# Queries, keys and values of the first attentions are made inside the attention's own loop, one batch at a time

## The edit

`attention_operands` is gone. `attention` itself takes 256 tokens of one batch at a time through normalisation, turning, projection, splitting, store and load: batches 0, 1 and 2 before the loop, batch n/2 + 3 while the half batches n and n + 1 are being worked on. The projections share PSUM bank 5 for that (banks 3 and 4 too before the loop), and row scores keep two banks, 0 and 1. The values' bias goes through Wo in `setup` and is added as a row to the residual; heads lie in another order, so that a batch's rows are stored with 6 DMAs of all 128 partitions and loaded with 4. The q and k parts of one batch are 128 x 512 f32, as many elements as before in total. Splitting runs on GpSimd in the loop (in the causal case its first two operations run on ScalarE and VectorE). GpSimd's copy of values (L611) goes.

```diff
@@ constants @@
-PART_Q = [0, 1, 2, 0, 1, 0]
-PART_K = [0, 0, 0, 1, 1, 2]
-SPLIT_ROWS = D * len(PART_Q)
-SHIFT_ROW = 96
+PART_Q = [0, 0, 0, 1, 1, 2]
+PART_K = [0, 1, 2, 0, 1, 0]
...
-        rope[h * D:(h + 1) * D, h * D:(h + 1) * D] = rot.T @ perm
+        rope[h * D:(h + 1) * D, h::H] = rot.T @ perm
...
@@ setup @@
+                pe.wait_ge(s["turn"], 1)
+                t.matmul(ps[:, 6, 0:P], turn, raw["f_Wo"], start=True, stop=True)
+                t.matmul(ps[:, 7, 0:P], turn, raw["a_Wo"], start=True, stop=True).then_inc(s["pe"], 1)
+                pe.wait_ge(s["v_rows"], 1)
+                t.matmul(ps[:, 4, 0:P], f_bv, raw["f_Wo"], start=True, stop=True)
+                t.matmul(ps[:, 5, 0:P], a_bv, raw["a_Wo"], start=True, stop=True).then_inc(s["rows"], 1)
...
@@ attention_operands is removed; attention @@
-def attention_operands(nc, m, name, weights, biases, v_bias, dram, twice):
+FIRST = (slice(0, 6), slice(6, TILES))
...
+def attention(nc, m, name, weights, biases, row, Wo, dram, causal, twice):
...
     OH = 8
     PAIRS = OH // 2
     NO = 2 * B
     HEADS = NO * OH
-    RO = 6
+    RB = 4
+    VB = 4
+    EARLY = 3
     LEAD = 22
-    S_BANKS = 3
+    S_BANKS, C_BANKS = 2, 3
     ROW = len(PART_Q) * D
-    LOADS, SHIFTS = 4, 4
+    STORES, LOADS, SHIFTS = 6, 4, 2
...
+        def row_bank(g):
+            return S1[g % S_BANKS]
+        def col_bank(n, j):
+            return S2[(n * OH + j) % C_BANKS]
+        def own_bank(c):
+            return S2[c - 1] if c in (1, 2) else m.ps[:, 5, :]
...
@@ gpsimd @@
+                def scale(c):
+                    pool.wait_ge(s["nmr"], 1 if c < EARLY else 2)
+                    if not twice:
+                        wait_past(pool, s["zt_ps"], c - 1)
+                    to = m.xi[:, tiles(c), :] if twice else z[:, c % 2]
+                    g.tensor_tensor(to, m.x[:, tiles(c), :], per_token("rstd", c), ALU.mult).then_inc(s["scaled"], 1)
+                def move(c):
+                    pool.wait_ge(s["scaled"], c + 1)
+                    to = m.xi[:, tiles(c), :] if twice else z[:, c % 2]
+                    g.tensor_tensor(to, to, per_token("nmr", c), ALU.add).then_inc(s["shifted" if twice else "z"], 1)
+                def scale_again(c):
+                    pool.wait_ge(s["rstd2"], 1 if c < EARLY else 2)
+                    pool.wait_ge(s["shifted"], c + 1)
+                    wait_past(pool, s["zt_ps"], c - 1)
+                    g.tensor_tensor(z[:, c % 2], m.xi[:, tiles(c), :], per_token("rstd2", c), ALU.mult).then_inc(s["z"], 1)
+                def add_row(c):
+                    pool.wait_ge(s["z"], c + 1)
+                    to = out[:, tiles(c), :]
+                    g.tensor_tensor(to, to, row.unsqueeze(1).to_broadcast([P, 2, P]), ALU.add).then_inc(s["kept"], 1)
+                def top(c):
+                    pool.wait_ge(s["qk"], c + 1)
+                    wait_past(pool, s["stored"], (c - 1) * 16 * STORES)
+                    g.tensor_copy(parts[:, c % 2, :, 0], qk[:, c % 2]).then_inc(s["top"], 1)
+                def remain(c):
+                    pool.wait_ge(s["top"], c + 1)
+                    pool.wait_ge(s["low"], c)
+                    g.tensor_tensor(rest, qk[:, c % 2], parts[:, c % 2, :, 0], ALU.subtract).then_inc(s["rest"], 1)
+                def middle(c):
+                    pool.wait_ge(s["rest"], c + 1)
+                    g.tensor_copy(parts[:, c % 2, :, 1], rest).then_inc(s["mid"], 1)
+                def low(c):
+                    pool.wait_ge(s["mid"], c + 1)
+                    g.tensor_tensor(parts[:, c % 2, :, 2], rest, parts[:, c % 2, :, 1], ALU.subtract).then_inc(s["low"], 1)
...
+                for c in range(EARLY):
+                    scale(c)
+                    move(c)
+                    if twice:
+                        scale_again(c)
                 g.memset(vals.rearrange("p u t j c -> p (u t j c)"), 0.0).then_inc(s["blank"], 1)
                 pool.wait_ge(s["blank"], 1)
+                g.memset(vals[:, :, :, :, D].rearrange("p u t j -> p (u t) j"), 1.0).then_inc(s["blank"], 1)
+                g.memset(vals[:, :, :, :, WIDE + D].rearrange("p u t j -> p (u t) j"), 1.0).then_inc(s["blank"], 1)
...
                         if causal:
                             mask(n, j)
-                        if j == 1 and n + 1 < NO:
-                            take_values(n + 1)
+                        if even and c < B:
+                            if j == 1 and not causal:
+                                top(c)
+                            if j == 2 and not causal:
+                                remain(c)
+                            if j == (6 if causal else 4):
+                                middle(c)
+                            if j == (7 if causal else 5):
+                                low(c)
+                        if not even and c + 1 < B:
+                            if j == 0:
+                                scale(c + 1)
+                            if j == 1:
+                                move(c + 1)
+                            if j == 2 and twice:
+                                scale_again(c + 1)
+                            if j == 4:
+                                add_row(c + 1)
...
@@ sync @@
+                def store(c):
+                    sp.wait_ge(s["low"], c + 1)
+                    for k, (r, n) in enumerate(((0, 3), (3, 2), (5, 1))):
+                        sp.dma_start(dram["qk_rows"][c, 0, r:r + n].rearrange("r p t -> p r t"),
+                                     parts[:, c % 2, 0, k].unsqueeze(1).to_broadcast([P, n, T])).then_inc(s["stored"], 16)
+                        sp.dma_start(dram["qk_rows"][c, 1, r:r + n].rearrange("r p t -> p r t"),
+                                     parts[:, c % 2, 1, 0:n]).then_inc(s["stored"], 16)
+                def load(c):
+                    sp.wait_ge(s["stored"], (c + 1) * 16 * STORES)
+                    wait_past(sp, s["col_scores"], (c - RB + 1) * 2 * OH)
+                    for h in range(2):
+                        for w, to in enumerate((qr, kr)):
+                            of = dram["qk_rows"][c, w].rearrange("r (d g two) t -> two (r d) g t", d=D, two=2)
+                            sp.dma_start(to[half(h, ROW), c % RB], of[h]).then_inc(loaded[c % RB], 16)
...
+                for c in range(EARLY):
+                    store(c)
+                    load(c)
                 store_shift(0)
                 store_shift(1)
                 for n in range(NO):
-                    if n + RO < NO:
-                        sp.wait_ge(s["col_scores"], n * OH + OH)
-                        load(n + RO)
+                    c = n // 2 + EARLY
+                    if n % 2 == 1 and c < B:
+                        store(c)
+                    if n % 2 == 0 and EARLY <= c - 1 < B:
+                        load(c - 1)
...
@@ tensor @@
+                def turn_tokens(c):
+                    pe.wait_ge(s["z"], c + 1)
+                    if c >= EARLY:
+                        pe.wait_ge(s["v"], c)
+                    for k in range(2):
+                        last = t.transpose(own_bank(c)[:, k * P:(k + 1) * P], z[:, c % 2, k, :], m.const("ident"))
+                    last.then_inc(s["zt_ps"], 1)
+                def project_qk(c):
+                    pe.wait_ge(s["zt"], c + 1)
+                    t.matmul(own_bank(c)[:, 0:T], Wq, zt[:, c % 2], start=True, stop=True)
+                    t.matmul(own_bank(c)[:, T:2 * T], Wk, zt[:, c % 2], start=True, stop=True).then_inc(s["qk_ps"], 1)
+                def project_v(c):
+                    pe.wait_ge(s["qk"], c + 1)
+                    for k in range(2):
+                        last = t.matmul(own_bank(c)[:, k * P:(k + 1) * P], zt[:, c % 2, k * P:(k + 1) * P], Wv,
+                                        start=True, stop=True)
+                    last.then_inc(s["v_ps"], 1)
...
-                        wait_past(pe, s["maxed"], bank_free(n, at))
-                    k = half(j % 2, ROW)
+                        if g % (2 * OH) == 0:
+                            pe.wait_ge(loaded[c % RB], (c // RB + 1) * (16 * LOADS))
+                        wait_past(pe, s["maxed"], g - S_BANKS + 1)
...
+                turn_tokens(0)
+                project_qk(0)
+                turn_tokens(1)
+                project_qk(1)
+                turn_tokens(2)
+                project_v(0)
+                project_qk(2)
+                project_v(1)
+                project_v(2)
...
@@ tensor, in the loop over n and j @@
+                        if even and j == 1 and c < B:
+                            project_qk(c)
...
+                        if not even and j == 4 and c + 1 < B:
+                            turn_tokens(c + 1)
...
+                        if even and j == 6 and c < B:
+                            project_v(c)
...
@@ scalar @@
+                def copy_tokens(c):
+                    act.wait_ge(s["zt_ps"], c + 1)
```

(115 more changed lines are left out.)

275 lines of the change are left out of this document (101 added, 174 removed).

## What the kernel has to compute

```python
x = x + 0.5 * ffn(_layernorm(x), ...)       # _L0_ffn_ref
x = x + attn(_layernorm(x), ...)            # _L0_attn_ref
x = x + 0.5 * ffn(_layernorm(x), ...)       # _L0_ffn_ref
...                                         # three more steps, untouched

# in ffn: xn is layer-normalised once more
q, k, v = xn @ Wq, xn @ Wk, xn @ Wv         # each [B, S, 16, 8]
attn = softmax(einsum('bhqd,bhkd->bhqk', q, k) / sqrt(8))
x = x + einsum('bhqk,bhkd->bhqd', attn, v).reshape(B, S, D) @ Wo

# in attn: k and v have one head for all, q and k are rotated per head
q, k = apply_rope(x @ Wq + bq), apply_rope(x @ Wk + bk)
scores = where(tril, q k^T / sqrt(8), -inf)
x = softmax(scores) @ (x @ Wv + bv) ... @ Wo + bo
```

## The kernel as it stood

| | |
|---|---|
| time, median of 3 runs | 1842.48 us (1837.54 to 1843.54) |
| profiled execution | 1836.48 us, its span 1834.8 us |
| granted TensorE clock, mean | 0.877 of full speed |
| busy: PE (matmul), DVE (VectorE), ACT (ScalarE), POOL (GpSimd) | 1335.0, 1192.2, 904.5, 702.2 us |
| DMA | 120.84 MB in 157,794 packets, of them q1: 94.37 MB |
| `TENSOR_REDUCE` of row scores, L840 | 512, 320.7 us busy, mean 678 ns, idle before them 76.2 us |
| `MATMUL` of row scores, L683 | 1536, first start 112.9 us, last 983.7 us |

### Its profile

How to read it: one execution, slowest core, us unless ns; L and a number is a source line. 1 busy time by engine, 2 the same in 40 slices (tenths; PEclk the granted TensorE clock), 3 DMA queues, 4 the chain that set the end, 5 groups by cost and what they waited for, 6 DMA issues and landing times. The chain is left out here.

```text
span 1834.8 us, 38111 instructions
## 1 busy us (share of the span) xinstructions
PE 1335.0 (73%) x11992; PEld 900.4 (49%) x12004; DVE 1192.2 (65%) x3539; ACT 904.5 (49%) x2028; POOL 702.2 (38%) x1135
## 2 busy tenths in 40 slices
PE   0658888677658886668887597569997456499991
PEld 0314444345324443324443364369997243499991
DVE  2959885245858885868895244476665673766663
ACT  0328777332326765337787233127775332077661
POOL 0501110301526666401110402157776343477771
PEclk9959999689859998869999698699999686799996
DMA  7552220000542220642220000001111301011115
GB/s 208 164 174 72 66 70 20 1 1 0 196 151 72 73 73 3 209 137 72 63 72 11 1 1 23 23 15 50 48 52 38 92 1 46 3 46 47 51 49 143
DMA packets 157794, 120.84 MB, mean 66 GB/s; under 512 B 22906, under 2 KB 133640, under 8 KB 157612
## 3 DMA queue, kind: packets, MB, share of 16 engines
q1 hardware_dynamic: 138780, 94.37, 17.4%
q0 software_dynamic: 9216, 17.85, 3.5%
q10 hardware_dynamic: 9616, 6.34, 1.2%
HBM read 65.12 MB, written 53.48 MB: 65 GB/s over the span
## 5 line engine op out<-in xcount | busy, mean ns | idle before, releaser
L792 ACT ACTIVATE arena<-ps 128x512 f32<-128x512 f32 (+1 forms) x768 | 396.9, 565 | 96.2 <-PE ps L696 92.3
L840 DVE TENSOR_REDUCE arena<-ps 128x2 f32<-128x512 f32 x512 | 320.7, 678 | 76.2 <-PE ps L683 73.5
L683 PE MATMUL ps<-arena 48*128 48x256 bf16 (+1 forms) x1536 | 251.4, 279 | 96.9 <-DMA arena<-k_parts 82.6
L696 PE MATMUL ps<-arena 50*128 50x256 bf16 (+1 forms) x1536 | 228.8, 269 | 7.3 <-DMA arena<-arena 7.1
L683 PEld LDWEIGHTS ps<-arena 48*128 48x128 bf16 x1536 | 108.9, 97 | 220.9 <-DMA arena<-k_parts 83.7
L720 PE MATMUL ps<-arena 128*25 128x256 f32 (+1 forms) x3072 | 195.6, 373 | 3.2 <-POOL arena L618 0.6
L836 DVE CUSTOM_DVE_ANT_0 arena<-ps,maskb 128x128 bf16<-128x128 f32 (+1 forms) x512 | 147.7, 350 | 41.9 <-PE ps L683 40.3
L1485 POOL DMA_INDIRECT results<-arena x144 | 148.6, 1032 | 58.8 <-issue 40.2
L1475 POOL DMA_INDIRECT arena<-normed,arena x144 | 144.5, 1004 | 54.5 <-issue 35.4
L611 POOL COPY arena<-arena 128x72 f32<-128x72 f32 x192 | 40.7, 248 | 316.1 <-PE ps L720 316.0
L414 PE MATMUL ps<-cst,arena 128*128 128x128 f32 x288 | 58.8, 338 | 140.6 <-POOL arena L401 99.6
(11 more groups left out here) (226 smaller groups left out, 2653.9 us busy)
## 6 DMA issues: line engine op xcount, KB each, us to landing
q_rows<-arena SPq DMA_DIRECT2D x72, 256.0 KB, 3.3
k_parts<-arena SPq DMA_DIRECT2D x72, 256.0 KB, 3.6
arena<-q_rows SPq DMA_DIRECT2D x192, 96.0 KB, 2.3
arena<-k_parts SPq DMA_DIRECT2D x192, 96.0 KB, 2.4
arena<-results SPq DMA_DIRECT2D x16, 512.0 KB, 7.2
arena<-arena SPq DMA_DIRECT2D x384, 2.0 KB
normed<-arena SPq DMA_DIRECT2D x16, 256.0 KB, 2.3
arena<-normed,arena POOLq DMA_INDIRECT x144, 2.6
```

The source lines that it names most:

```text
L683: ins = t.matmul(bank(S1, n, at)[:, rows_at[qt][0]:rows_at[qt][1]], qr[k, n % RO, j // 2, qt * P:(qt + 1) * P], kr[k, n % RO, j // 2, keys ...
L696: ins = t.matmul(bank(S2, n, j)[:, cols_at[kt][0]:cols_at[kt][1]], kr[k, n % RO, j // 2, kt * P:(kt + 1) * P], qr[k, n % RO, j // 2, queries],
L792: a.activation(probs[:, j // QH, j % QH, 0:w], bank(S2, n, j)[:, 0:w], ACT.Exp, scale=SCALE)\
L840: last = v.tensor_reduce(to, bank(S1, n, at).rearrange("p (q k) -> p q k", q=2), AX.X, ALU.max)
```

## Timing with the edit

Slower: a run takes 2.5% more time than it did.

| | before | after |
|---|---|---|
| time, median | 1841.28 us, 4 runs | 1882.55 us, 4 runs (1880.31 to 1904.1) |
| ratio, 95% interval | | 1.0252 (1.0187 to 1.0317) |
| profiled execution, its span | 1836.48 us, 1834.8 us | 1904.1 us, 1902.1 us |
| packets of q1, MB | 138,780, 94.37 | 190,620, 94.41 |
| first row-score matmul | 112.9 us | 63.5 us |

What follows compares the result with a forecast made beforehand. The prediction took VectorE's row-score maxima to pace the loop, TensorE close behind, and a store-and-load-bound stretch before each loop. It summed 1842 - 132 (entries) + 62 (loop work) + 4 (setup) = 1776 us, range 1735 to 1825.

Steps and rivals of the forecast that it cites:

- The entry of each step: Ahead of each attention loop: 28 us to the first row score, 43 to 45 us saved per step, about 132 us in all.
- the weights folded in the setup: In setup: folding of weights adds about 4 us.
- What bounds the loop: Attention loop: VectorE's row-score maxima set the pace, busy 17.52 of 20 us, TensorE close behind at 17.65, partly waiting.
- The loop's price: Work added in the loop, for 13 batches a step: 1.6 us a batch, 62 us in all.
- The pieces: TensorE in the loop, each batch: two transposes, two f32 matmuls of 256 columns, two for values; about 2.5 us with gaps.
- The price of a projection: TensorE in the loop: each f32 matmul of 256 columns takes half of 0.66 us.
- only one bank is left filled: Loop: little added TensorE work hides, as one row-score bank stays filled while VectorE reads the other; no separate size.
- The way to the other side: Loops: TensorE's pieces stall both score streams and store-load chain falls behind; 5 us a batch, 195 us lost, 1909 us.
- Nine chances in a hundred for slower: Whole kernel: chance 0.09 of being slower by over 0.3%, against 0.87 faster and 0.04 within 0.3%.

## Looking back

### Why the prediction was wrong

**The main cause.** The loops over the batches grew by 195 us, more than the 144 us that the entries of the three steps gave back. The largest single item is the PSUM bank that the row scores lost: taken alone from the kernel before, it lengthens the three loops by 82 us and the kernel by 4.3% (1917.5 us against 1832.69 us). The second is GpSimd's order: with its subtraction for the new batch moved behind its split of the maxima, and nothing else changed, the kernel took 1828.34 us, 54 us less than the changed kernel. Differences between kernels split the growth into four, in the order of the table, so interactions are not told apart. The loops take 558.0 us before, in the third step 188.5 us:

| what | measured by (third step, three loops) | us in the third step | us in the three loops |
|---|---|---|---|
| two row-score banks instead of three | the kernel before with only that: 216.0, 640.2 | 27.5 | 82.2 |
| the batch's work on all engines, GpSimd's split of the maxima in time | the changed kernel with GpSimd's subtraction moved behind the split: 235.1, 693.5 | 19.1 | 53.3 |
| GpSimd late, TensorE waiting | the changed kernel with filler matmuls in the wait: 247.1, 717.4 | 12.0 | 23.9 |
| the clock that the wait brings down | the changed kernel as it is: 264.8, 752.6 | 17.7 | 35.2 |

The second row holds everything that the new work brings, waits for loads too. Each size is read from one execution of each kernel. The last two are the less certain: where the medians of whole kernels differ by 54 us (GpSimd's order) and 22 us (filler), the profiled executions differ by 80.6 and 36.6 us.

With GpSimd's order put right the kernel measured 0.9957 of the kernel before (0.9923 to 0.999), while the change measured 1.0252: the place of three GpSimd operations decided that the change loses. It would not have saved the prediction: 1828.34 us is still 52 us above 1776 us, and the bank is the larger item.

**The entry of each step: right.** Foretold: 28 us to the first row score, 43 to 45 us saved a step, 132 us in all, less 4 us for the weights folded in the setup. Measured: in the third step 25.6 us (from the first statistics at 744.05 to 769.6 us), and 49.4, 49.1 and 45.5 us saved, 144 us with the setup included. The 4 us for the setup do not show: the first step, which has it, saved the most.

**What bounds the loop: half right.** It was said that VectorE's maxima set the pace with TensorE close behind. VectorE was busy 17.5 of 20 us because three banks kept scores ready for it: in the kernel before with two banks it was busy 15.3 to 16.7 of 20 us in the third step's loop. Each maximum still takes 684 ns; VectorE's idle time before them went from 76.2 to 174.0 us. A count of busy time did not show that the banks were what kept it busy.

**The loop's price: the step that failed.** The prediction took 1.6 us a batch, 62 us in all. Measured: 5.4 us a batch in the steps without mask (a period of 17.5 in place of 12.1 us) and 2.5 us in the masked one (13.6 in place of 11.1 us), and 195 us in all, which is 5.0 us for each of the 39 batches. The pieces themselves were sized well: with GpSimd in time all of the work costs 53.3 us over two banks alone, where 62 us had been given for everything. In that there is some luck. The price of a projection, half of 0.66 us, was read from one of the two records that each f32 matmul left (48 records for the 24 projections of one line before); in the kernel with GpSimd's order put right, at a clock of 1.00, the two projections took 0.70 and 0.59 us. With 0.44 us for the transposes and 0.71 us for the values this is 2.4 us a batch, near the 2.5 us that had been given with gaps.

Two terms were missing. One is the bank: the text said that only one bank is left filled while VectorE reads the other, and gave it no number of its own; alone it costs 1.7 us a batch (13.8 in place of 12.1), 82 us in the three loops. The other is GpSimd's order in the steps without mask, with the clock that its wait brings down: 2.5 us a batch (17.5 in place of 14.95). It was not looked at, because GpSimd was busy only 2.4 of 20 us there. GpSimd stays mostly idle, busy 6.9 to 9.1 of 20 us. What counted was when in its order the split of the maxima stood: behind a conversion that waited for ScalarE and a subtraction of 1.16 us.

**The way to the other side: the right place, the wrong cause.** The text named TensorE's pieces stalling both score streams and a store-load chain falling behind, at 5 us a batch. The size was close to what happened. But the kernel without stores and without any projection in the loop still needed 219.6 us for the third step, much the same as two banks alone (216.0 us), so the pieces and the stores were not what stalled it most. The loads were not either in that step: from 800 to 1030 us TensorE waited 0.9 us for them. In the masked step the chain did fall behind: from 500 to 725 us TensorE waited 16.4 us for loads (16 times), where it did not wait for any in the middle of that step in the kernel before, nor in that kernel with two banks. Nine chances in a hundred for slower was too little for a change that puts work of five engines into a loop whose order is fixed.

**The clock: not foretold.** The rows showed the clock at 0.50 in the entry and 1.00 in the loops, and the prediction had no term for a change of it in the loops. In the changed kernel a wait of 0.97 us, in whose microsecond TensorE was 0.09 busy, was followed by 11 us at 0.50; behind the same wait of other batches the clock fell for a shorter time or not at all. The matmuls of the values took 1.92 us instead of 1.06 us there, and the batch from 891.0 to 910.75 us took 19.75 us, where the one from 840.34 to 856.03 us, at a clock of 1.00, took 15.7 us. Filling that wait with matmuls that nobody reads kept the clock at 1.00 and made the kernel faster, from 1.0252 to 1.0107 of the kernel before (1.0187 to 1.0317 and 1.0049 to 1.0164); that is the evidence that the fall of the clock is a cause and not a mark. The Trainium skill, page "TensorE: Matmul & The Clock Gate", section "A second HAM failure mode: psum-queue depth-cycling", describes a kernel that cycles through PSUM banks, in which short idle times of TensorE between groups of matmuls make the clock go up and down. This case's trace agrees: the idle time of 0.97 us and the fall to 0.50 behind it.

**What stays open.** What the bank costs inside the changed kernel was not measured alone, since all eight banks of the kernel are in use and none is left to give back. With GpSimd in time and a bank moved from the column scores to the row scores, the steps without mask became 7.4 and 7.6 us shorter, the masked one 3.8 us longer, and the kernel took 1830.39 against 1828.34 us. TensorE then waited 23.2 us for exponentials before column scores in the third step's loop, and not once with the bank at the column scores; that this eats the rest of the gain is argued. The masked step grew by 43.5 us, of which the bank is 24.5 us by the kernel before with two banks (205.4 against 180.9 us). The other 19 us are near the 16.4 us of waits for loads, but no run took those waits away. Nor was it looked into why the clock fell behind some of the waits and not behind others. Of the last 16.7 us of the profiled execution, behind the attention steps, the cause was not looked for.

### What to carry to other kernels

Work that is moved from a stage of its own into a tuned loop is paid by what it displaces: look for each buffer it takes (here a PSUM bank, 1.7 us a batch, 82 us in three loops) and for each hand-over in the loop in front of which it is put in an engine's order, also on an engine that is nearly idle. Before such a change is given up, look in its trace for a wait that comes back in every batch in the engine whose order holds the loop together (here TensorE), and for a granted clock below 1.00 behind it: here moving three operations of GpSimd by one or two heads was worth 54 us, 1882.55 against 1828.34 us. And when parts of a loop are priced by leaving them out, compare the granted clock of both kernels first.

### What the runs showed of the hardware that was not expected

- One wait of 0.97 us in an otherwise busy TensorE (0.09 busy in that microsecond) was followed by the granted clock falling from 1.00 to 0.50; it came back 11 us later although TensorE was busy nearly all of that time. The same wait in other batches (0.96 us) was followed by 3 us at 0.50 (at 828 us) or by none (at 812 us).
- Less work can be slower, in one execution of each kernel: with the projections left out of the masked step its clock stood at 0.50 to 0.88 from 500 to 680 us and it took 237.3 us, against 224.4 us with them, at a clock of 1.00 in all full windows from 540 to 700 us.
- The loads of a batch (192 KB each) took 4.8 us to land as 4 pieces of rows of all heads, against 2.3 to 2.4 us for pieces of 96 KB; in the third step's loop TensorE waited 0.9 us for them in all, in the masked step 16.4 us.
